# A fused decoder layer in which GpSimd normalises, SyncE's transfers and the last expert work stand in another order

## The edit

The change has five parts. (1) The normalisations of the first three halves move from VectorE to GpSimd; the first stands behind the mask loop, the others behind the next unit's split maxima. (2) SyncE's order: the sums of the first half come back one unit later, behind the maxima of unit 9; the keys' store moves from unit 11 to unit 6; the stores and loads around the steering stand at units 13 and 14; GpSimd starts the load of the chunk's context. (3) VectorE makes the last 1024 keys at step 42 in place of 90, into other memory, and their values are made at steps 69 and 71; several other places shift by one or two steps, and the chunk's keys are made at step 107 in place of 104. (4) In cross-attention GpSimd loads the first 1024 keys of unit 0 before it waits for the chunk's keys. (5) After the last step, weights' transposes and bias products stand earlier in TensorE's and ScalarE's queues, the upper experts of the last tile (u7) are multiplied by VectorE, two of the last transfers are issued by GpSimd, six small products are put ahead of the last transpose, and GpSimd's sums are split.

```diff
@@ -60,7 +60,7 @@
 SELF = UNITS * SELF_U
 STEPS = SELF + UNITS * NBLK
 ROWS = STEPS
-KV = 104
+KV = 107
 
 
 def X(j, b):
@@ -73,13 +73,13 @@
 
 
 
-RT_JOBS = {74: ("s0 spread",), 77: ("s0 y",), 90: ("k",), 98: ("count",), 100: ("flags",), KV - 1: ("km",),
-           X(1, 0): ("s1 spread",), X(1, 4): ("s1 y",), X(9, 0): ("x0 spread",), X(9, 4): ("x0 y",),
+RT_JOBS = {42: ("k",), 76: ("s0 spread",), 79: ("s0 y",), 94: ("count",), 99: ("flags",), KV - 1: ("km",),
+           X(1, 1): ("s1 spread",), X(1, 4): ("s1 y",), X(9, 1): ("x0 spread",), X(9, 4): ("x0 y",),
            X(10, 4): ("x0 logits",), X(14, 6): ("e0",), X(15, 1): ("e1",),
-           STEPS: ("x1 spread", "x1 y", "x1 logits", "e2", "e3")}
-ST_JOBS = {66: ("bias",), 85: ("s0 turn",), 88: ("s0 q",), 94: ("v0",), 96: ("v1",), KV: ("vm",),
-           X(2, 0): ("s1 turn",), X(2, 4): ("s1 q",), X(10, 2): ("x0 turn",),
-           STEPS: ("u0", "u1", "u2", "u3", "c0", "b0", "x1 turn", "u4", "u5", "u6", "u7", "c1", "b1")}
+           STEPS: ("x1 spread", "x1 y", "x1 logits", "e2", "e3", "u7")}
+ST_JOBS = {66: ("bias",), 69: ("v0",), 71: ("v1",), 86: ("s0 turn",), 88: ("s0 q",), KV: ("vm",),
+           X(2, 1): ("s1 turn",), X(2, 4): ("s1 q",), X(10, 2): ("x0 turn",),
+           STEPS: ("c0", "u0", "u1", "b0", "u2", "u3", "x1 turn", "u4", "c1", "u5", "b1", "u6")}
 
 
 def ring(order, banks):
...
@@ -408,7 +406,7 @@
             for h in range(UNITS):
                 if h:
                     max_rows(h)
-                if h >= 2 and h != 9:
+                if h >= 2:
                     o_rows(h - 2)
                 if h in (1, 2):
                     if h == 1:
@@ -434,23 +432,22 @@
                     load(be[:, :], t["be"], "in_w")
                 if h == 4:
                     load(ctxn[:, :], t["ctxT"][:, KPAD - KS:KPAD], "ctx_in")
-                if h == 8:
-
-                    o_rows(7)
-                    o_back("s", 0, 8)
-                if h == 11:
+                if h == 6:
                     sp.wait_ge(S("rt_free"), number(RT_AT, "k"))
                     for b in range(4):
                         load(kd[:, b * DH:(b + 1) * DH, 0:KS],
-                             (kx_hi[:, 0:KS].bitcast(F32), kx_lo[:, 0:KS])[b // 2], "kd_out")
+                             (khi.bitcast(F32), kz)[b // 2], "kd_out")
+                if h == 9:
+                    o_back("s", 0, 8)
                 if h == 12:
                     store_x_queries(0)
                     gather_x_queries(0)
                 if h == 13:
-                    more_keys()
                     sp.wait_ge(S("pen_made"), 1)
                     for k, c in enumerate((*range(CHUNKS - 4, CHUNKS), CHUNKS - 5)):
                         load(pd[:, k * KC:(k + 1) * KC], penr[32 * (c % 4) + c // 4:32 * (c % 4) + c // 4 + 1, :], "pen_out")
+                if h == 14:
+                    more_keys()
                     sp.wait_ge(S("pen_out"), 16 * 5)
                     sp.wait_ge(S("k_clean"), 2)
                     for k_ in (Kr, Kc):
...
@@ -530,7 +527,7 @@
             def load_mask(m):
                 q, w = m // 2, m % 2
                 if m >= 2:
-                    h = (m - 2) * 4 // 5
+                    h = (m - 2) * 3 // 4
                     pool.wait_ge(S("mask_used"), m - 1)
                     if h:
                         pool.wait_ge(S(f"max_in{h % 2}"), 16 * (h // 2 + 1))
...
@@ -543,11 +540,15 @@
                 step(g_.tensor_scalar(hi, hi.bitcast(F32), sign, None, ALU.mult))
                 g_.tensor_tensor(o, hi.bitcast(F32), z, ALU.add).then_inc(S(name), 1)
 
-            def inverse_std(a, ph):
+            def normalise(a, ph):
                 k, w = NORMS[a, ph], tiles(ph)
                 pool.wait_ge(S("var"), 4 * k)
                 step(g_.tensor_scalar(rstd[:, w], mv[:, w, 1], EPS, None, ALU.add))
                 g_.tensor_tensor(rstd[:, w], rstd[:, w], mhalf[:, :], ALU.pow).then_inc(S("std"), 1)
+                pool.wait_ge(S("std"), k)
+                for q in range(4 * ph, 4 * ph + 4):
+                    g_.tensor_scalar(x[:, q, :], x[:, q, :], mv[:, q, 0:1], rstd[:, q:q + 1],
+                                     ALU.subtract, ALU.mult).then_inc(S("xn"), 1)
 
             def low_x_queries(ph):
                 pool.wait_ge(S("st_free"), number(ST_AT, f"s{ph} q"))
...
@@ -612,20 +613,19 @@
                 if m == 7:
                     pool.wait_ge(S("in_w"), 16 * 15)
                     g_.tensor_copy(bv_wide[:, :], bv_x[:, :].to_broadcast([P, P])).then_inc(S("bias_tile"), 1)
-                if m == 8:
+                if m == 10:
                     pool.wait_ge(S("q_out"), 64)
+                    pool.wait_ge(S("kd_out"), 64)
                     g_.tensor_copy(Vx[:, :, :, DH:VW], real[:, :].unsqueeze(2).unsqueeze(3).to_broadcast([P, NB, HEADS, 1])) \
                         .then_inc(S("vx_ones"), 1)
                 if m == 9:
                     g_.memset(mxc[:, :, :, :], LOWEST).then_inc(S("mx_init"), 1)
-                if m == 14:
-                    inverse_std("s", 0)
+            normalise("s", 0)
             pool.wait_ge(S("mask_added"), 2 * QT)
             g_.tensor_copy(acc, acc8).then_inc(S("mask_counts"), 1)
-
+            low_x_queries(0)
             pool.wait_ge(S("st_free"), number(ST_AT, "bias"))
             step(g_.tensor_tensor(bo_sum[:, :], bo_sum[:, :], bo["x"][:, :], ALU.add))
-            low_x_queries(0)
             next_bias(0)
 
             pool.wait_ge(S("steered"), 1)
...
@@ -686,13 +686,16 @@
                         pool.wait_ge(S("mpv"), CBLK * (j + 1))
                     g_.tensor_copy(vst[:, w, :, :], Vx[:, w, h:h + 2, :]).then_inc(S(f"vs{half}"), 1)
 
+                pool.dma_start(ctxm[:, :], t["ctxT"][:, (NP - 1) * KC:NP * KC]).then_inc(S("mctx"), 16)
+                load_rows(0, 0)
+                load_rows(0, 1)
+                load_cols(0, 0)
+                stage_v(0, 0)
                 pool.wait_ge(S("kd_more"), 65)
+                load_rows(0, 2)
+                load_cols(0, 1)
                 pool.wait_ge(S("mv_done"), 2)
-                for part in range(3):
-                    load_rows(0, part)
-                for half in range(2):
-                    load_cols(0, half)
-                    stage_v(0, half)
+                stage_v(0, 1)
                 for part in range(3):
                     load_rows(1, part)
                 split_max(0)
...
@@ -704,11 +707,11 @@
                     if j + 2 < UNITS:
                         load_rows(j + 2, 1)
                         load_rows(j + 2, 2)
-                    norm_work(j)
                     if j + 1 < UNITS:
                         load_cols(j + 1, 0)
                         split_max(j + 1)
                         stage_v(j + 1, 0)
+                    norm_work(j)
                     if j + 3 < UNITS:
                         load_rows(j + 3, 0)
 
...
 
+
+            pool.wait_ge(S("o_copied"), 2 * UNITS)
+            for q in range(2, 4):
+                pool.dma_start(aTr[P - DH - 64 * (1 - q // 2):P - 64 * (1 - q // 2), (q % 2) * 256:(q % 2 + 1) * 256],
+                               osb[32 * q:32 * q + DH, 1, :]).then_inc(S("o_last"), 16)
             upper_experts(0, 0, 2)
+            pool.wait_ge(S("st_free"), number(ST_AT, "b0"))
+            pool.wait_ge(S("f_sum"), 4 * 4)
+            add(x[:, 0:4, :], x[:, 0:4, :], be_rows[0])
             upper_experts(0, 2, 4)
-            pool.wait_ge(S("st_free"), number(ST_AT, "b0"))
-            add(be_rows[0], be_rows[0], e_sum[0][:, :, :])
-            pool.wait_ge(S("f_sum"), 4 * 4)
-            g_.tensor_tensor(x[:, 0:4, :], x[:, 0:4, :], be_rows[0], ALU.add).then_inc(S("bias_in"), 1)
+            pool.wait_ge(S("xn"), 16)
+            g_.tensor_tensor(x[:, 0:4, :], x[:, 0:4, :], e_sum[0][:, :, :], ALU.add).then_inc(S("bias_in"), 1)
             pool.wait_ge(S("f_var"), 4)
             step(g_.tensor_scalar(rstd[:, 0:4], mv[:, 0:4, 1], EPS, None, ALU.add))
             g_.tensor_tensor(rstd[:, 0:4], rstd[:, 0:4], mhalf[:, :], ALU.pow).then_inc(S("f_std"), 1)
             upper_experts(1, 0, 2)
+            pool.wait_ge(S("st_free"), number(ST_AT, "b1"))
+            add(be_rows[1][:, 0:2, :], be_rows[1][:, 0:2, :], e_sum[1][:, 0:2, :])
             upper_experts(1, 2, 3)
-            upper_experts(1, 3, 4)
-            pool.wait_ge(S("st_free"), number(ST_AT, "b1"))
-            g_.tensor_tensor(be_rows[1], be_rows[1], e_sum[1][:, :, :], ALU.add).then_inc(S("bias_in"), 1)
+            g_.tensor_tensor(be_rows[1][:, 2, :], be_rows[1][:, 2, :], e_sum[1][:, 2, :], ALU.add).then_inc(S("bias_in"), 1)
 
 
         @block.vector
...
@@ -951,11 +962,11 @@
                     .then_inc(S("mx"), 1)
 
             def last_keys():
-                dve.wait_ge(S("mask_used"), 2 * QT - 1)
+
                 dve.wait_ge(S("in_w"), 16 * 15)
                 src = ready("k")[:, 0:KS]
```

(150 more changed lines are left out.)

## The program it belongs to

```python
def _layernorm(x, axis=-1, eps=1e-05):
    m = jnp.mean(x, axis=axis, keepdims=True)
    v = jnp.var(x, axis=axis, keepdims=True)
    return (x - m) / jnp.sqrt(v + eps)
# self attention: x (1, 1024, 128), 16 heads of 8, one key/value head of 8, no mask
x = _layernorm(x + attn(x, x, Wq, Wk, Wv, Wo, biases))
# cross attention: ctx (1, 6404, 128), 16 heads of 8, mask (1024, 6404) int32: 0 is "leave out"
#   scores = where(mask == 0, -1e9, Q K^T / sqrt(8)); in this input it is 1 on the last keys alone
x = _layernorm(x + xattn(x, ctx, mask, ...))
# experts: 8 of 128x128; the best one by the router's softmax, times its weight
logits = x @ router_w.T + router_b
weights, top1 = max(softmax(logits)), argmax(softmax(logits))
y = (x @ expert_w[top1].T + expert_b[top1]) * weights
x = _layernorm(x + y)
```

## Where the time went without the edit

| What | Value |
|---|---|
| Time, median of 3 runs | 511.29 us (508.17 to 512.1) |
| Profiled execution: its own time / its span in the profile | 510.64 us / 508.9 us |
| PE (TensorE) busy | 446.8 us (88%) |
| DVE (VectorE) busy | 413.9 us (81%) |
| ACT (ScalarE) busy | 362.6 us (71%) |
| POOL (GpSimd) busy | 227.3 us (45%) |
| Mean granted TensorE clock | 0.949 of full speed |
| VectorE maximum of one row block, self / cross | 1222 / 1225 ns |
| ScalarE exponential, 128x512 | 598 ns |

### Its profile

One profiled execution on the slowest core, in us unless ns is written; L12 is line 12 of the kernel. 1 busy time (PEld: TensorE's weight loads), 2 busy tenths in 40 slices (PEclk: granted clock), 3 DMA queues, 4 the chain that ended last, 5 costly groups with the idle time before them and its releaser, 6 DMA issues.

```text
span 508.9 us, 10753 instructions
## 1 busy us (share of the span) xinstructions
PE 446.8 (88%) x3872; PEld 175.0 (34%) x3873; DVE 413.9 (81%) x564; ACT 362.6 (71%) x708; POOL 227.3 (45%) x330
## 2 busy tenths in 40 slices
PE   7999899998877968999978969999979989999691
PEld 2433333333322333333423323333433333333440
DVE  5999999999798878999876977999977989951462
ACT  6248888888564656888656867888757788878633
POOL 4834899875692100523244442444442344320342
PEclk9799999999897999999988997999998999999967
DMA  5769976666520374212311391222211122111001
GB/s 138 294 162 314 284 276 233 251 209 233 193 106 1 127 161 84 82 36 72 90 49 31 105 148 38 64 64 63 77 35 52 54 63 58 50 32 30 4 10 35
DMA packets 24661, 56.09 MB, mean 110 GB/s; under 512 B 6410, under 2 KB 16024, under 8 KB 22556
## 3 DMA queue, kind: packets, MB, share of 16 engines
q0 software_dynamic: 7424, 37.76, 22.9%
q1 hardware_dynamic: 16280, 17.24, 13.3%
q10 hardware_dynamic: 900, 0.35, 0.3%
HBM read 45.60 MB, written 9.18 MB: 108 GB/s over the span
## 4 chain that ended last, share of the span: by engine, by line
PE 59%; DVE 15%; DMA 9%; ACT 6%; issue 5%; POOL 3%; SPq 3%; ACTq 1%; POOLq 0%; DVEq 0%
PE O L1453 23%; PE ST L1688 11%; PE ST L1480 6%; PE RT L1681 5%; DVE mxs L910 5%; DMA Qs<-mxr 5%; PE RT L1468 3%; ACT prob L1250 3%; DVE mxc L926 2%; DMA Kc<-kd 2%; SPq L314 2%; PE RT L1575 2%; DVE x L1035 1%; PE O L1431 1%; DMA od_s<-osb 1%
## 5 line engine op out<-in xcount | busy, mean ns | idle before, releaser
L1250 ACT ACTIVATE prob<-ST 128x512 f32<-128x512 f32 x512 | 278.4, 598 | 63.4 <-PE ST L1480 27.9
L926 DVE TENSOR_REDUCE mxc<-RT 128x2 f32<-128x1024 f32 x128 | 151.6, 1225 | 24.7 <-PE RT L1681 24.3
L910 DVE TENSOR_REDUCE mxs<-RT 128x2 f32<-128x1024 f32 x128 | 152.8, 1222 | 15.7 <-PE RT L1468 13.4
L1688 PE MATMUL ST<-Qs,Kc 64*128 64x512 f32 x320 | 121.0, 462 | 4.2 <-DMA Kc<-kd 4.0
L1681 PE MATMUL RT<-Kr,Qs 64*128 64x512 f32 (+1 forms) x384 | 116.7, 409 | 0.3 <-DVE mxc L926 0.2
L1453 PE MATMUL O<-prob,vst 128*9 128x256 f32 x1280 | 102.0, 391 | 7.0 <-ACT prob L1250 6.3
L669 POOL DMA_DIRECT2D Kr<-kd x96 | 47.8, 502 | 122.5 <-PE RT L1681 107.0
L1480 PE MATMUL ST<-Qs,Kself 64*128 64x512 f32 x256 | 96.2, 450 | 6.9 <-DMA Qs<-mxr 6.7
L1468 PE MATMUL RT<-Kself,Qs 64*128 64x512 f32 x256 | 91.2, 467 | 2.3 <-DVE Kself L881 0.9
L1453 PE MATMUL O<-prob,Vs 128*9 128x256 f32 x1024 | 80.7, 387 | 4.2 <-ACT prob L1250 4.2
L1688 PEld LDWEIGHTS ST<-Qs,Kc 64*128 64x128 f32 x320 | 51.6, 189 | 72.1 <-issue 39.3
(11 more groups left out here) (205 smaller groups left out, 320.0 us busy)
## 6 DMA issues: line engine op xcount, KB each, us to landing
big<-in_mask POOLq DMA_DIRECT2D x16, 1664.0 KB, 7.0
Kc<-kd POOLq DMA_DIRECT2D x64, 80.0 KB, 2.2
Kr<-kd POOLq DMA_DIRECT2D x64, 64.0 KB, 2.1
od_s<-osb SPq DMA_DIRECT2D x16, 128.0 KB, 3.1
kd<-big SPq DMA_DIRECT2D x4, 512.0 KB, 5.5
Qs<-qd_x SPq DMA_DIRECT2D x8, 256.0 KB
od_x<-osb SPq DMA_DIRECT2D x14, 128.0 KB, 1.7
Qs<-qd_s SPq DMA_DIRECT2D x12, 128.0 KB, 6.6
```

The lines of the kernel that those rows point to most:

```text
L910: freed(v.tensor_reduce(mxs[:, h % 2, c2, :].rearrange("p (f t) -> p f t", f=2)[:, :, q], bank[:, :].rearrange("p (f k) -> p f k", f=2), A ...
L926: return v.tensor_reduce(o[:, :, u % 4], src, AX.X, ALU.max)
L1250: freed(nc.scalar.activation(prob[:, s % SLOTS, f * HALF:(f + 1) * HALF], bank[:, :], ACT.Exp))
L1688: mm = mmul(o[:, :], Kc[STACK[f], b * P:(b + 1) * P], Qs[STACK[f], j, :], start=True, stop=not gen, skip_group_check=True)
```

## Measured

Run time went down by 5.0%.

The changed kernel takes 485.0 us in the median of 4 runs (484.09 to 487.14), beside 511.14 us for the kernel before in the same session. The ratio is 0.9496, with a 95% interval of 0.9447 to 0.9544: 5% faster, some 26 us. The span of the profiled execution is 482.1 us in place of 508.9.

The account below looks back on a forecast made before the run. VectorE and TensorE were taken to share the pace in self-attention. The terms -6 -4 -5 -5 +1 +1.5 = -17.5 us led from 511.3 to 493.8 us, predicted as 494 us, range 485 to 504.

Parts of the forecast that it names:

- The first normalisation: First normalisation in self-attention: four small VectorE operations took 7.52 us; moving them to GpSimd ahead of its conversion saves 6 us.
- The two later normalisations: The second and third normalisations, moved to GpSimd: each frees VectorE of under 1 us.
- GpSimd's split maxima first: Cross-attention, GpSimd's queue: the split of the maxima ahead of the norm work takes 4 us off.
- SyncE's batches behind the maxima: SyncE's sums, key stores and steering loads, behind maxima or far from query traffic: 5 us off; unit 6 returns 1.5.
- The end: Behind the last experts: table load, bias products and GpSimd's sum beside other work, 5 us off; VectorE's products return 1.
- The way to slower: First normalisation late by one 5.73 us conversion, two units' maxima late, no tail gain: about 517 us; slower, chance 0.03.

## Review

### Why the forecast had the places right and the gain too small

The kernel went from 511.1 to 485.0 us (ratio 0.9496). The forecast was 494 us with a range of 485 to 504, so the time lies at the range's very edge: the direction and the places were right, the gain was sized a third too low (17.5 us of 26). That the time still lies inside is luck; two of its four runs, 484.1 and 484.5 us, lie below the range. The main cause of the gain is two places in GpSimd's queue. The kernel before, changed by these two alone (a conversion that waits for the normalisation, and one line that puts normalisation work behind the next unit's maxima), took 492.3 us, ratio 0.9637 (0.9584 to 0.969): 18 of the 26 us. The forecast gave these two places 10 us. It priced no more than about what TensorE waited and left out what each wait costs behind it: where TensorE had stood, its granted clock fell, to 0.5 for some microseconds, and the same products took longer.

Units are numbered from 0, and 16 to 31 are cross-attention; the length of one is the distance of two of ScalarE's copies of the sums.

- *The first normalisation, 6 us, because VectorE's four operations stood beside GpSimd's 5.73 us conversion.* The mechanism was the named one, and the size a little small: unit 10 lost 7.5 us, of which 5.9 were TensorE's wait and 1.6 its slower clock behind it (0.52 in the next 4.8 us); about 1 us was given back in units 11 to 13. But the remedy credited was not the one that works: with the normalisation left on VectorE and only the conversion made to wait, unit 10 fell from 20.48 to 12.92 us; with it on GpSimd, to 12.95. One of VectorE's operations had lasted 5.87 us beside the conversion, where the median is 0.34. This is what the Trainium skill's page "SBUF — State Buffer", section "Who interferes with whom", describes: VectorE in a two-port mode and GpSimd take a shared port pair for a whole instruction, and the other one blocks. The trace agrees on the blocking for one instruction's length; no run here shows in which mode VectorE's operation was.
- *The two later normalisations free VectorE of under 1 us each.* Each took 1.10 us, and nothing of it reached the end. With all three on VectorE in the changed kernel, the cross units were as long to within 0.02 us (16.33, 14.83, 16.34 against 16.34, 14.81, 16.33), and the kernel took 486.8 us, which its interval does not tell from 485.0.
- *GpSimd's split maxima first, 4 us.* This is the step that failed, by its size: the one line moved in the kernel before gave 10.0 us in three units (17, 18 and 25) and took the kernel to 501.7 us, ratio 0.9821 (0.9751 to 0.9891). TensorE waited 8.2 us for split maxima in four places, and the prediction took 4 us of them without saying why the rest should stay. In the three units 6.8 us of waiting went away and 0.8 us of another wait came. The other 4.0 us stood in no wait: TensorE's granted clock in these units was 0.90 to 0.91 and became 1.00, and the same products kept it busy 42.5 us in place of 46.5.
- *SyncE's batches behind the maxima, 5 us, less 1.5 us given back by the key stores in unit 6.* Sized wrongly in both directions, and right in the balance, which is luck. Units 11 to 13 gained 7.9 us and units 8 and 9 0.8; units 5 and 6 gave back 5.5 (VectorE's 2.6 us for the keys, which merely changed their place, 1.1 us of waiting for the product, and 2.1 us for maxima that landed late because the stores took 10.9 us beside the mask loads, 5.5 before). The price varies: with the normalisation back on VectorE and the keys' places unchanged, units 6 and 7 were another 2.4 us longer. With the keys back in their late place the kernel took 486.4 us, ratio 0.952 (0.9456 to 0.9585), not to be told from the changed one, and units 11 to 13 took 45.5 us, 44.8 in the kernel before: of SyncE's moves only the keys' counted there. By the units the early keys are worth some 2 to 3 us. The prediction had priced the transfers' meeting, and not that moved work costs its full time again where it lands.
- *The end, 5 us less 1.* It gave 1.9 us in the two profiled executions. Behind the last expert product the way got shorter, 9.2 us in place of 13.7, as forecast: the table load runs beside GpSimd's sums and the last sum is 0.45 us in place of 1.30. VectorE's four products took 1.5 us and cost nothing, as they ended 2.8 us before the sum that VectorE waited for. But the last expert product itself came 2.5 us later behind the last unit: transposes and bias products now stand ahead of it, and TensorE ran at a granted clock of 0.76 in the stretch before it. The six small products ahead of the last transposes did their part for these (0.63 us in place of 1.09), while the clock was 0.60 in the 6 us behind them; no run leaves them out. A kernel with the same instructions at the end had 0.87 in place of 0.76, two products in 1.02 us in place of 1.91, and an end 1.7 us shorter, for which no run shows a cause. Over the kernels measured, the old end took 37.1 to 38.5 us in five and the new one 33.7 to 35.4 in three, so the term is worth about 3 us, known to no better than a microsecond or two.
- *The way to slower, 517 us.* It is 511.3 us and one conversion of 5.73 and leaves no room for the late maxima that it names. GpSimd normalised in time, right ahead of the conversion; late maxima did come, 2.1 us of waiting in unit 6.
- *Left out:* the projections' shift by one step gave about 0.6 us in each of two pairs of units by the trace, too little for the measured time (the ratio stayed at 0.9646 beside 0.9637). About 1.1 us more in unit 17 goes by the trace with the transposes of the normalised half, which the change puts one step later, so that TensorE no longer waits 0.8 us for the normalisation; no run moves them alone.

### What to carry to other kernels

Measure a pipelined kernel by the length of each unit, from one instruction that runs once in each: the difference of two kernels then falls apart into places, and waits of 6.8 us can stand for 10. Price a wait of TensorE with what its clock costs behind it: compare the busy time of the same products and the granted clock, unit by unit. Before work is moved to another engine, ask whether the engine or only its neighbour in time costs the microseconds; here a wait ahead of one long GpSimd instruction did what the move did. In a queue that runs in order, put what the next unit waits for ahead of what has slack, and price moved work at its full time in its new place.

### What the runs showed of the hardware

- A 128x128 VectorE operation on SBUF that takes 0.34 us took 5.87 us beside a GpSimd conversion of 5.73 us, and 1.05 us beside a GpSimd addition that ended with it; VectorE's maxima of 1.22 us, which read PSUM, ran beside it at their usual length (in the changed kernel two took 2.44 us there).
- GpSimd took 0.79 us for the operation that takes VectorE 0.34 us.
- Four stores of 512 KB took 5.5 us in the median from issue to landing in their late place, and 10.9 us beside the mask loads (9.8 in another kernel with the same places).
- TensorE's granted clock was 1.00 in the 5.6 us before it stood for 5.9 us, 0.52 in the 4.8 us behind that wait and 1.00 again in the next 4.2 us; behind a wait of 2.5 us it was 0.50 from 260 to 262 us. 1.00 is its level of 2.4 GHz and 0.50 that of 1.2 GHz. In the same units of the kernels without these waits it was 1.00.
- In the last stage the granted clock of TensorE differed between kernels with the same instructions there, 0.76 and 0.87 of full speed as a mean of the stretch, which lies between its levels of 1.2 and 2.4 GHz, so part of the stretch ran at the lower one.
